# More filler products between the first stages of a gated delta rule layer

## The edit

The first group of fillers grows from 10 to 14, the second from 3 to 4, the third from 2 to 3. Three new groups of two products of 512 columns are issued behind the decay product, behind the key norms and behind the key transposes. Nothing else differs.

```diff
-KEEP = {"first": 10, "h1": 3, "ms": 2, "y": 10, "h": 36}
+KEEP = {"first": 14, "h1": 4, "ms": 3, "ssk": 2, "gram": 2, "n": 2, "y": 10, "h": 36}
 JUNK = 256
 FRONT_JUNK = 512
...
             mm(bank[:, 4, NT * H * C:NT * H * C + NT * H], chunk_first[:, :], col(a_dec), start=True, stop=True).then_inc(a_mm, 1)

+            keep_warm(KEEP["ssk"], 3, FRONT_JUNK)
             pe.wait_ge(ksq_ready, 1)
             pe.wait_ge(decay_ready, 1)
             pe.wait_ge(a0_taken, 1)
             for i in range(NT):
                 last = mm(bank[:, 4, i * H:(i + 1) * H], ksq[:, 0, i * P:(i + 1) * P], const["head_sum"], start=True, stop=True)
             last.then_inc(ssk_mm, 1)
+            keep_warm(KEEP["gram"], 3, FRONT_JUNK)
             pe.wait_ge(q_ready, 1)
...
             last.then_inc(ktok_mm, 1)
+            keep_warm(KEEP["n"], 7, FRONT_JUNK)

             pe.wait_ge(ktok_ready, 1)
             pe.wait_ge(vraw_ready, 1)
```

## The program it belongs to

```python
h = _rmsnorm(_layernorm(x, ln1_g, ln1_b), rms_in_w)     # x itself normalised first
q = _causal_conv_silu(h @ Wq, conv_q_w)
k = _causal_conv_silu(h @ Wk, conv_k_w)
v = _causal_conv_silu(h @ Wv, conv_v_w)
q = _l2norm(q) * Kd ** (-0.5)
k = _l2norm(k)
g = -jnp.exp(A_log) * jax.nn.softplus(h @ Wa + dt_bias)
beta = jax.nn.sigmoid(h @ Wb)
# per token: S = S * exp(g); S += k (v - k S) beta; o = q S
```

## Where the time went without the edit

| | before |
|---|---|
| time, median of 3 (lowest to highest) | 75.97 us (75.72 to 76.60) |
| profiled execution, its own time | 76.02 us |
| profiled span, core 7, the slowest | 73.7 us |
| spans of cores 0 to 7 | 73.0, 72.8, 72.6, 71.8, 71.7, 71.7, 72.9, 73.7 us |
| mean granted clock of cores 0 to 7 | 0.836, 0.761, 0.788, 0.786, 0.809, 0.804, 0.789, 0.745 |
| busy on core 7: TensorE, VectorE, ScalarE, GpSimd | 53.4, 46.6, 29.7, 24.4 us |
| filler products on core 7 | 61, busy 13.8 us |
| TensorE in 25:31 on core 1, clock 0.50 | 6.00 us busy, 171 products |

### One profiled run, no edit

One profiled execution on the slowest core, in us unless ns is written; L12 is line 12 of the kernel. 1 busy time (PEld: TensorE's weight loads), 2 busy tenths in 40 slices (PEclk: granted clock), 3 DMA queues, 4 the chain that ended last, 5 costly groups with the idle time before them and its releaser, 6 DMA issues.

```text
span 72.9 us, 2343 instructions; the slowest of 8 cores (71.7 to 73.7 us)
## 1 busy us (share of the span) xinstructions
PE 53.4 (73%) x978; PEld 37.5 (51%) x978; DVE 46.6 (64%) x173; ACT 29.7 (41%) x79; POOL 24.4 (33%) x42
## 2 busy tenths in 40 slices
PE   3996593336579699989838984854999992995470
PEld 1321391225367579978624652642953460983350
DVE  4385549941997715548701258969779969999530
ACT  5204058929873066003321394401296733231310
POOL 5031800190499999200520520693400430000000
PEclk9999999975555555559998579755555999999999
DMA  0949830000000000000000000000000000000002
GB/s 5 207 65 263 285 142 4 0 0 0 0 9 0 9 0 13 0 9 0 9 0 9 0 0 9 0 0 0 0 0 0 0 0 0 4 0 0 0 5 67
DMA packets 1306, 2.03 MB, mean 28 GB/s; under 512 B 144, under 2 KB 1168, under 8 KB 1296
## 3 DMA queue, kind: packets, MB, share of 16 engines
q1 hardware_dynamic: 1296, 1.89, 10.6%
HBM read 1.76 MB, written 0.13 MB: 26 GB/s over the span
## 4 chain that ended last, share of the span: by engine, by line
PE 31%; DVE 30%; POOL 13%; issue 8%; ACT 8%; DMA 6%; SPq 1%; DVEq 0%; POOLq 0%
PE bank L584 7%; DMA first_sb<-first 6%; POOL v_sum L386 4%; PE bank L792 3%; DVE x L1069 3%; PE bank L619 3%; PE bank L748 2%; PE bank L731 2%; PE bank L833 2%; POOL v_acc L388 2%; POOL q_sum L376 2%; ACT L472 2%; DVE hh L1186 2%; PE bank L681 2%; PE bank L672 2%
## 5 line engine op out<-in xcount | busy, mean ns | idle before, releaser
L590 PE MATMUL bank<-idle 128*128 128x256 bf16 (+1 forms) x61 | 13.8, 387 | 1.9 <-DVE idle L841 1.2
L590 PEld LDWEIGHTS bank<-idle 128*128 128x128 bf16 x61 | 6.6, 113 | 8.0 <-issue 4.1
L1039 DVE TENSOR_TENSOR state<-grow,bank 128x64 f32<-128x64 f32 x6 | 1.3, 221 | 5.8 <-PE bank L731 5.6
L360 POOL TENSOR_TENSOR r<-var,minus_half 128x2 f32<-128x2 f32 x2 | 1.4, 716 | 6.8 <-DVE var L1165 5.1
L416 POOL TENSOR_TENSOR w_xs<-late_sb,w_inv 128x768 f32<-128x768 f32 x1 | 1.5, 1492 | 5.9 <-DVE w_inv L1023 5.9
L360 POOL TENSOR_TENSOR f_o<-ms_o,minus_half 128x4 f32<-128x4 f32 x2 | 2.2, 1108 | 3.8 <-DVE ms_o L1055 3.8
L748 PE MATMUL bank<-wk,ka 32*32 32x64 f32 x64 | 2.0, 263 | 1.7 <-issue 1.3
L376 POOL TENSOR_TENSOR q_sum<-taps_q 128x512 f32<-128x512 f32 x1 | 1.4, 1409 | 5.5 <-ACT taps_q L467 5.5
L520 ACT ACTIVATE wk<-bank 128x384 f32<-128x384 f32 x2 | 1.0, 492 | 5.5 <-PE bank L584 5.5
L804 PE MATMUL bank<-const_sb,w_q 128*128 128x128 f32 x9 | 2.0, 378 | 1.3 <-DVE w_q L1177 1.3
L422 POOL TENSOR_TENSOR gw<-gate_act,gate_sb 128x256 f32<-128x256 f32 x2 | 1.4, 725 | 4.0 <-ACT gate_act L527 4.0
(11 more groups left out here) (250 smaller groups left out, 156.0 us busy)
## 6 DMA issues: line engine op xcount, KB each, us to landing
late_sb<-late SPq DMA_DIRECT2D x1, 768.0 KB, 7.4
gate_sb<-gate SPq DMA_DIRECT2D x1, 224.0 KB, 5.0
ln_rows_sb<-ln_rows SPq DMA_DIRECT2D x1, 192.0 KB, 3.1
first_sb<-first SPq DMA_DIRECT2D x1, 151.0 KB, 4.3
const_sb<-const SPq DMA_DIRECT2D x1, 130.0 KB, 4.9
x_sb<-x SPq DMA_DIRECT2D x1, 128.0 KB, 2.4
value_sb<-value SPq DMA_DIRECT2D x1, 128.0 KB, 4.8
out<-out_sb SPq DMA_DIRECT2D x2, 64.0 KB, 1.6
```

The source lines that it names most:

```text
L360: return pool.tensor_tensor(out, base, exponent, ALU.pow)
L590: mm(bank[:, b, 512 - size:], idle[:, 0:P], idle[:, 0:size], start=True, stop=True)
```

## A guess before measuring

The slowest core, core 7 at 73.7 us, was taken to set the end, with TensorE's granted clock deciding. Sum: 75.97 - 0.7 (core 7) - 0.3 (middle) = 75.0 us, range 73.6 to 76.4.

## Timing with the edit

Change in run time: -0.63%.

| | before | with the change |
|---|---|---|
| time, median of 20 (lowest to highest) | 76.17 us (75.50 to 77.28) | 75.52 us (74.86 to 77.14) |
| ratio, 95% interval | | 0.9937 (0.9911 to 0.9964) |
| profiled execution: its time, slowest span | 76.02 us, 73.7 us | 75.50 us, 73.6 us |
| spans of cores 0 to 7 | as above | 72.2, 72.4, 72.1, 72.3, 72.2, 73.6, 71.9, 73.6 us |
| mean granted clock of cores 0 to 7 | as above | 0.828, 0.803, 0.829, 0.811, 0.811, 0.797, 0.805, 0.768 |

The change gains 0.6%, half of the 1.3% that was forecast.

What follows compares the result with a forecast made beforehand.

Steps and rivals of the forecast that it cites:

- keeps core 7 at the full clock, so 0.7 us reaches the time: Stretch 10:15: filling core 7's 1.51 us front gap keeps full clock; the end passes to cores at 72.7 to 73.0 us.
- the 1.0 us that was counted for it: Core 7, stretch 10:15: TensorE saves 2.8 us at full clock, but ScalarE's taps follow it, so 1.0 us counts.
- The front costs nothing, at most 0.4 us: Front: six more fillers take 1.5 us; four fit the 1.51 us gap, the rest end before the transposes at 9.01 us.
- The pairs fit the waits: Middle: a new pair takes 0.85 us at half clock, half that at full, in waits of 1.02, 0.89 and 0.81 us.
- In the middle an earlier return of the clock is worth perhaps 0.3 us: Half-clock stretch from near 16 to about 31 us: an earlier return to full clock gains perhaps 0.3 us.
- And no more: Caps the middle's gain at 0.3 us, since core 0 had the earlier clock return and still took 73.0 us.

Runs made afterwards that it cites:

- a second set of runs: The whole change repeated with no edit, against the kernel before on one chip: 75.69 us, ratio 0.9996 (0.9929 to 1.0064).

## Review

### Why the prediction was wrong

The direction was right and the size was twice too large: 1.3% forecast, 0.63% measured (75.52 us against 76.17 us, ratio 0.9937, interval 0.9911 to 0.9964), and a second set of runs gave 0.9996 (0.9929 to 1.0064). The times that follow come from later sets, in which the kernel before took 75.54 us or, on another chip, 75.94 us; the one that belongs to a time stands with it. The main cause of the small outcome is that neither part of the change bought clock where it counts. Two fillers each behind the decay product, the key norms and the key transposes leave the main fall of the granted clock about where it was: on all eight cores of the trace it came between 14.4 and 17.7 us, where it had come between 14.2 and 16.2 us on six cores and at 9.1 and 9.2 us on two, and the block products in the stretch from 25 to 31 us ran at half clock, 1.2 GHz, on seven of eight cores, as before. With four fillers in each place, and none added in front, the fall moved to 22.5 us or later on every core and the kernel took 74.80 us against 75.94 us, a ratio of 0.9883 (0.9830 to 0.9935).

**The step that failed: "keeps core 7 at the full clock, so 0.7 us reaches the time".** The prediction read the end from one execution, in which core 7 had fallen to half clock at 9.2 us and took 73.7 us. The mechanism happened as far as the traces can say: with the change no core fell before 14 us, and the key product behind the hidden rows ran at half clock on 3 of 24 cores in the three traces with the front as before, on none of 40 in the five with six or twelve fillers more. (Idle time like that of core 7 does not bring the fall by itself: with the pairs alone one core stood idle among its front fillers for 1.54 us, in two gaps, and kept the full clock.) Its price was mis-sized. With the six added front fillers alone, and none in the middle, the kernel took 75.99 us against 75.54 us, a ratio of 1.0045 (0.9976 to 1.0114), so this term is worth 0.2 us at most, not 0.7 us.

Part of core 7's lateness was none of the clock's, and the prediction did not see it. In that trace core 7 began its key products 1.74 us behind the median core (18.55 us against 16.81 us), and 0.97 us of this was there when it transposed the hidden rows at 9.01 us: its layer norm rows had landed late, and fillers do not bring them sooner. Half clock cost it 0.85 us against the cores at full clock, near the 1.0 us that was counted for it (the parts are taken against different cores, so they do not add up exactly); of the 2.8 us by which TensorE's busy time in 10:15 differed from that of a core at full clock, most never reached the key products.

And such a core is not in every run, and not always the one that ends last. In 19 runs of the kernel before beside these experiments a core with a mean clock under 0.77 was the slowest in 3 and level with the slowest in one; in the other 15 the end was set by a core with another pattern of the clock, and curing the first leaves the second. In the profiled execution of the change itself the end was set by a core whose last store took 1.7 us longer than on the others and by one at half clock from 38.5 to 55.6 us. (In 8 runs on another chip it was the slowest in 4, so how rare it is differs. The mean clock is also only a stand-in for the early fall.) With four fillers in the middle the ratio was 0.9884 with the front's six and 0.9883 without, on two chips and each good to 0.5 to 0.7%, so no worth of the six shows there either.

**"The front costs nothing, at most 0.4 us".** It costs little. The room for six more was read from core 7, whose rows were the latest; on the other cores TensorE stood idle among the front fillers for 0.1 to 1.3 us and not 1.51 us. And the prediction took 0.25 us for each further filler, while only those behind the clock's rise run so: on core 5 the 21 fillers took 7.15 us, because about twelve of them went at 0.43 us each (12 at 0.43 and 9 at 0.21 make 7.1 us). They ended past the moment at which the rows were ready, and the transposes of the hidden rows started 0.1 to 0.4 us late on five of eight cores, and up to 0.7 us late in the trace of the repeat. Overdone, this cost is plain: with twelve more fillers than before in front and none in the middle, the transposes came 1.17 us later and the kernel lost 1.4% (76.89 us against 75.94 us, ratio 1.0143, interval 1.0054 to 1.0231), with no later fall of the clock to show for it.

**"The pairs fit the waits".** Right: at full clock they took 0.59 us and left 0.93 to 1.18 us idle behind them, and where one ran at half clock, in 1.06 us, the next products still started on time. That they fitted so easily at full clock was the sign that they were few.

**"In the middle an earlier return of the clock is worth perhaps 0.3 us".** The change did not bring that return: in 25:31 one core of eight was above half clock, as before. With the pairs alone the kernel took 75.41 us against 75.54 us, a ratio of 0.9967 (0.9905 to 1.0029), which can neither confirm the 0.3 us nor exclude it. "And no more" was too low for what full clock there can bring: four fillers in each place, which held the clock longer, gained 0.9 us. The prediction also had the long stretch end at about 31 us; in the trace it ended at 32.2 to 36.7 us on the seven cores other than core 0. That 0.9 us is still little has reasons that the prediction did not name. From the key products to the value transposes the pace is mostly GpSimd's: 8.0 us on the median core before and after, 7.8 us with four fillers in each place. From there on TensorE sets it, and in that last kernel a core at full clock came through 3.3 us sooner (7.1 us against 10.4 us), but then had two pauses without a releaser, 1.20 and 1.75 us, and met a clock that fell at 36.8 us, while that of four other cores rose between 36.2 and 37.2 us; behind the recurrence it was level with them. Core 0 of the kernel before, on which the prediction leaned, lost its lead the same way: pauses of 0.89 and 1.67 us, and half clock from 36.7 to 43.5 us.

The Trainium skill, page "TensorE: Matmul & The Clock Gate", section on the HAM clock gate, says that the throttled state is the default and that activity releases it. The runs agree in kind: with four fillers in each place the clock stayed at 1.00 to 22.5 us or longer, with two it had fallen by 17.7 us (18.8 us in the repeat). They do not agree if activity is read off the profile's busy time: core 5 was busy for 6.00 of 6.00 us in 25:31 and its clock stayed at half. The Trainium skill's section on HAM oscillation, on the same page, puts the falls of another kernel down to waits for loads longer than the 2 us of products between them. The waits that the pairs left on core 5 ahead of its fall were only 1.18 and 0.93 us long, so the trace agrees at most in that an idle array stands ahead of the fall.

What stays open: where the measured 0.6% came from. The pairs alone have the better mean of the two parts, but its interval holds 1, and the repeat of the whole change showed none. And the pauses without a releaser were not tried; in all traces each of 0.4 us or more ended 1.24 to 1.56 us behind the landing of a 16 KB packet of instructions, which points to TensorE waiting for its program.

### What to carry to other kernels

Fillers are to be sized by the wait they stand in, at the clock that they are to keep: two products of 512 columns in a wait that still idles 1 us did nothing for the clock, four moved its fall from 14 to 18 us to 22.5 us or later. Fillers ahead of the first real work are dear once they outlast the wait: 1.17 us of delay there cost 1.4% of 76 us, nearly all of it. And on eight cores the profiled slowest core is one draw: before a gain is priced at its excess over the next, ask in how many runs such a core is the slowest, and how much of its excess was there before the stage in question (here 0.97 of 1.74 us).

### What the runs showed of the hardware that was not expected

The granted clock is shown as 1.00 in the first slices of the page, while the first fillers went at 0.43 us each and later ones at 0.21 us, half the time: ahead of the first change on record, the pace of the products tells the clock and the row does not.

TensorE busy for 6.00 of 6.00 us with 172 small products did not bring the clock back: core 5 stayed at 0.50 from 16.4 to 36.9 us. So a full busy share in the profile is no sign that the clock will rise.

The pauses named "issue" grow with TensorE's lead. Where the clock rose only at 36.5 to 36.9 us the one ahead of L748 (L751 in the kernels after) was 0.8 us in the trace of before on core 7 and 0.24 us on core 5 after the change; where the block stage ran at full clock, on core 7 with four fillers in each place, there were two, 1.20 and 1.75 us, and core 4 after the change, at full clock from 28 us, had 0.50 and 1.75 us. The profile shows no semaphore that ends them, but each of the 57 pauses of 0.4 us or more there, in eight traces of eight cores, ended 1.24 to 1.56 us behind the landing of a 16 KB packet on the instruction queue. At full clock 64 of the small products took 1.10 us and at half clock 1.93 us, so a TensorE at full clock may outrun the supply of its instructions; that this is the cause is inferred from the times and was not tried.

A higher mean clock is a poor measure of a shorter span. Within the runs of the kernel before, cores under 0.77 were slower than those at 0.80 to 0.82 (72.9 against 72.0 us), yet with the change repeated 0.826 against 0.805 went with 72.07 against 71.89 us for the mean core.
